# Sorted rows that carry x, an addition in SBUF on GpSimd, and a plain scatter of the results

**Profile.** The page is one execution under the profiler, slowest core; times in us unless marked ns, Lnnn a source line. Parts: engine busy times, 40 slices in busy tenths (PEclk is TensorE's granted clock), DMA queues, the critical chain, the costliest instruction groups (busy, mean ns, idle before and its releaser), DMA issues.

```text
span 227.9 us, 4740 instructions
## 1 busy us (share of the span) xinstructions
PE 192.5 (84%) x1544; PEld 148.8 (65%) x1544; DVE 121.0 (53%) x460; ACT 109.6 (48%) x271; POOL 94.8 (42%) x116
## 2 busy tenths in 40 slices
PE   7999692997999998799998997777687999999910
PEld 3973231896899997565766873655276989798800
DVE  1945941533142337978998849788577454111000
ACT  3445558444445476532323475464543545455400
POOL 4000027776343075471000000766162877777870
PEclk9999979799999999999999999955779999999985
DMA  7993314479557353114999910212532354432120
GB/s 178 366 390 119 92 49 150 139 245 352 189 155 240 131 174 83 47 46 161 387 380 380 367 39 0 91 50 86 214 85 47 50 72 51 70 50 37 15 16 3
DMA packets 26863, 33.02 MB, mean 145 GB/s; under 512 B 3512, under 2 KB 17976, under 8 KB 26840
## 3 DMA queue, kind: packets, MB, share of 16 engines
q1 hardware_dynamic: 18192, 26.05, 33.0%
q0 software_dynamic: 5072, 4.68, 11.5%
q10 hardware_dynamic: 3576, 2.00, 3.3%
HBM read 11.13 MB, written 15.23 MB: 116 GB/s over the span
## 4 chain that ended last, share of the span: by engine, by line
PE 50%; DMA 15%; DVE 13%; issue 6%; POOL 5%; ACT 5%; SPq 2%; POOLq 1%; DVEq 1%
PE bank L1169 12%; PE bank L1107 4%; DMA ringX<-rows 4%; DMA ring<-table 3%; PE bank L1127 3%; POOL w1f L396 3%; PE bank L1156 3%; DMA out<-ybuf,ringX 3%; PE bank L1157 3%; PE bank L1158 3%; PE bank L1102 2%; PE bank L1233 2%; PE bank L1235 2%; PE bank L1234 2%; POOL out L422 2%
## 5 line engine op out<-in xcount | busy, mean ns | idle before, releaser
L1169 PE MATMUL bank<-ring,act 128*128 128x128 f32 x304 | 44.0, 288 | 0.0
L422 POOL DMA_INDIRECT out<-ybuf,ringX x23 | 36.2, 1574 | 15.5 <-ACT ybuf L490 7.8
L389 POOL DMA_INDIRECT ringX<-rows,idx x23 | 22.8, 990 | 41.8 <-DMA rows<-xn 28.6
L861 DVE TENSOR_TENSOR xl<-bank,xh 128x128 f16<-128x128 f32 x46 | 13.2, 290 | 47.7 <-ACT xh L462 47.6
L1169 PEld LDWEIGHTS bank<-ring,act 128*128 128x128 f32 x304 | 36.8, 191 | 2.5
L415 POOL DMA_INDIRECT rows<-pay,pos x16 | 15.9, 992 | 50.4 <-DVE pos L793 39.3
L468 ACT ACTIVATE act<-bank 128x512 f32<-128x512 f32 x46 | 27.5, 597 | 17.1 <-PE bank L1158 14.1
L1156 PE MATMUL bank<-xh,ring 128*128 128x128 f16 x152 | 29.8, 230 | 3.6 <-DMA ring<-table 1.9
L1157 PE MATMUL bank<-xl,ring 128*128 128x128 f16 x152 | 29.8, 231 | 0.0
L1158 PE MATMUL bank<-xh,ring 128*128 128x128 f16 x152 | 29.7, 230 | 0.0
L462 ACT CAST xh<-bank 128x128 f16<-128x128 f32 x46 | 12.1, 264 | 31.7 <-PE bank L1144 31.7
(11 more groups left out here) (226 smaller groups left out, 404.2 us busy)
## 6 DMA issues: line engine op xcount, KB each, us to landing
rows<-padrow SPq DMA_DIRECT2D x4, 2080.0 KB, 16.1
ring<-table SPq DMA_DIRECT2D x13, 512.0 KB, 4.2
w1f<-w_in SPq DMA_DIRECT2D x4, 512.0 KB, 7.8
table<-w_in SPq DMA_DIRECT2D x4, 512.0 KB, 10.9
ringX<-rows SPq DMA_DIRECT2D x23, 65.0 KB, 1.9
sorted_y<-ybuf ACTq DMA_DIRECT2D x7, 192.0 KB, 3.2
x<-x_in SPq DMA_DIRECT2D x4, 256.0 KB, 5.4
rows<-xn SPq DMA_DIRECT2D x4, 256.0 KB, 2.3
```

The costliest lines, as they stand in the source:

```text
L389: nc.gpsimd.indirect_dma_start(out=ringX[:, n % RX, 0:D], out_offset=None, in_=rows0, in_offset=bass.IndirectOffsetOnAxis(ap=idx[:, n:n + ...
L422: nc.gpsimd.indirect_dma_start(out=out, out_offset=bass.IndirectOffsetOnAxis(ap=ringX[:, n % RX, D:D + 1].bitcast(U32), axis=0), in_=ybuf[ ...
L1169: last = nc.tensor.matmul(o, act[:, n % RING, c * P:(c + 1) * P], weights_of(n)[1][:, c * P:(c + 1) * P], start=False, stop=(c == HC - 1))
```

**Old kernel.**

| | before |
|---|---|
| median of 3 runs (lowest, highest) | 233.25 us (232.73, 237.4) |
| profiled execution: own time, span | 230.02 us, 227.9 us |
| TensorE busy, over the span | 192.5 us (84%) |
| VectorE, ScalarE, GpSimd busy | 121.0, 109.6, 94.8 us |
| TensorE busy from 176 to 216 us (second expert stage) | 39.25 of 40 us, granted clock 1.00 |
| granted clock from 150 to 166 us | 0.60 |
| DMA over the span | 33.02 MB, mean 145 GB/s |
| of it the fill of the regions | 4 x 2080 KB, issued from 105.2 us on |
| last result scatter starts on GpSimd, after ScalarE's last result at 217.26 us | 219.70 us |

**Reference program.**

```python
x = x + 0.5 * ffn(layernorm(x))      # top-1 of 8 experts, hidden 512
x = x + attention(layernorm(x))      # linear attention with RoPE, a 5-tap convolution, a gate
x = x + 0.5 * ffn(layernorm(x))      # the same experts again

def ffn(x):
    probs = softmax(x @ Wr + br)
    top, e = max(probs), argmax(probs)
    h = gelu(x @ W1[e] + b1[e])
    return (h @ W2[e] + b2[e]) * top
```

**Change tried.** The sorted row grows from 130 to 258 floats: normalized row, token number, weight, x. x itself now lives in that buffer, so that the row scatter takes it along. In the second stage GpSimd adds x, read from the tile's row buffer, to the tile's result in SBUF and scatters the sum to `out` without adding; the store of x to `out` and GpSimd's wait for it are gone. The fill of the regions is gone too. In its place SyncE writes 128 pad rows behind the last row of each region, at an address held in a register, each write between two row loads; the first fixed tile's load waits for all eight. Each region is 128 rows longer. To make room, four scratch tiles of the attention stage move into a part of `w1f` that is free by then.

```diff
-PAY = D + 2
-REGION = TOKENS
+PAY = 2 * D + 2
+REGION = TOKENS + P
...
-        x = sb("x", [P, NB, D])
+        pay = sb("pay", [P, NB, PAY])
+        x = pay[:, :, D + 2:PAY]
...
-        padrow = sb("padrow", [P, PADROWS, PAY])
+        padrow, padtab = sb("padrow", [P, PAY]), sb("padtab", [P, EXPERTS], I32)
...
-        t1, t2, t3, t4 = (sb(f"t{i}", [P, STEP]) for i in range(4))
+        t1, t2, t3, t4 = (w1f[:, EXPERTS // 2 + i, :] for i in range(4))
...
             sp.wait_ge(pads_set, 1)
-            for t in range(NB // 2, NB):
-                sp.wait_ge(back_done[t], 16)
-            flat = padrow[:].rearrange("p k w -> p (k w)")
-            for c in range(4):
-                sp.dma_start(rows1[0:PADBASE, :].rearrange("(e c p k) w -> c p e (k w)", e=EXPERTS, c=4, k=PADROWS)[c],
-                             flat[:, None, :].to_broadcast([P, EXPERTS, PADROWS * PAY])).then_inc(cleared, 16)
-            sp.dma_start(rows1[PADBASE:ROWS1, :].rearrange("(b p k) w -> p b (k w)", p=P, k=PADROWS),
-                         flat[:, None, :].to_broadcast([P, 2, PADROWS * PAY])).then_inc(cleared, 16)
-
-            for a in range(4):
-                sp.wait_ge(x_updated, a + 1)
-                sp.dma_start(out[a * STEP:(a + 1) * STEP, :].rearrange("(t p) d -> p t d", p=P), x[:, 4 * a:4 * a + 4, :]
-                             ).then_inc(out_set, 16)
+            sp.dma_start(rows1[PADBASE:ROWS1, :].rearrange("(b p) w -> p b w", p=P), padrow[:, None, :].to_broadcast([P, EXPERTS, PAY])
+                         ).then_inc(spare_rows, 16)
+
+            def write_pads(e):
+
+                r = sp.value_load(padtab[0:1, e:e + 1], min_val=0, max_val=PADBASE)
+                sp.dma_start(rows1[bass.ds(r, P), :], padrow[:]).then_inc(padded, 16)
+
...
-            for i in range(EARLY, NT):
-                if i == FIXED:
+            sp.wait_ge(spare_rows, 16)
+            for i in range(EARLY, FIXED):
+                load_rows(NT + i)
+                if i == FIXED - EXPERTS:
                     sp.wait_ge(fixed_ready, 1)
+                if i >= FIXED - EXPERTS:
+                    write_pads(i - FIXED + EXPERTS)
+            sp.wait_ge(padded, 16 * EXPERTS)
+            for i in range(FIXED, NT):
                 load_rows(NT + i)
-            sp.wait_ge(out_set, 64)
...
-            pool.wait_ge(cleared, 16 * 5)
...
-            pool.wait_ge(out_set, 64)
             for i in range(NT):
                 n = NT + i
                 pool.wait_ge(y_copied, n + 1)
+                nc.gpsimd.tensor_tensor(ybuf[:, i % RY, :], ybuf[:, i % RY, :], ringX[:, n % RX, D + 2:PAY], ALU.add).then_inc(y_summed, 1)
+                pool.wait_ge(y_summed, i + 1)
                 nc.gpsimd.indirect_dma_start(
                     out=out, out_offset=bass.IndirectOffsetOnAxis(ap=ringX[:, n % RX, D:D + 1].bitcast(U32), axis=0),
-                    in_=ybuf[:, i % RY, :], in_offset=None, bounds_check=TOKENS - 1, oob_is_err=False,
-                    compute_op=ALU.add).then_inc(added[i % RY], 16)
+                    in_=ybuf[:, i % RY, :], in_offset=None, bounds_check=TOKENS - 1, oob_is_err=False).then_inc(added[i % RY], 16)
...
-                nc.vector.tensor_tensor(rowtab[:, FIXED:NT], take[:], base, ALU.add).then_inc(fixed_ready, 1)
+                nc.vector.tensor_tensor(rowtab[:, FIXED:NT], take[:], base, ALU.add)
+                nc.vector.tensor_copy(padtab[:], run[:]).then_inc(fixed_ready, 1)
```

More of the change, by code:

```diff
@@ L26 @@
 BPARTS = 3 * EXPERTS
-PAY = D + 2
-REGION = TOKENS
+PAY = 2 * D + 2
+REGION = TOKENS + P
 PADBASE = EXPERTS * REGION
 ROWS1 = PADBASE + EXPERTS * P
-PADROWS = 4
 STEP = 512
@@ L145, in program @@
         xn = sb("xn", [P, NB, D])
-        pay = sb("pay", [P, NB, PAY])
         xrT = sb("xrT", [P, 4, STEP])
@@ L222, in program @@
         pay_ready, pos1_ready = sem("pay_ready"), sem("pos1_ready")
-        cleared, fixed_ready = sem("cleared"), sem("fixed_ready")
+        spare_rows, padded, fixed_ready = sem("spare_rows"), sem("padded"), sem("fixed_ready")
+        y_summed = sem("y_summed")
         scattered = [sem(f"scattered{g}") for g in range(3)]
-        out_set = sem("out_set")
         w_landed = [sem(f"w_landed{s}") for s in range(RW)]
@@ L379, in _ @@
             pool.wait_ge(pool_step, 1)
-            nc.gpsimd.memset(padrow[:, :, D:D + 1].bitcast(I32), TOKENS).then_inc(pads_set, 1)
+            nc.gpsimd.memset(padrow[:, D:D + 1].bitcast(I32), TOKENS).then_inc(pads_set, 1)
             pool.wait_ge(head_loaded, 16)
@@ L919, in times_table @@
             def times_table(product, b, c):
-                return nc.vector.tensor_tensor(two(product[:]), two(bank[b][:]), cf[:, None, c:c + SEQ].to_broadcast(seq3), ALU.mult)
+                return nc.vector.tensor_tensor(two(product), two(bank[b][:]), cf[:, None, c:c + SEQ].to_broadcast(seq3), ALU.mult)
             def rope_q(a):
@@ L929, in rope_q @@
                 v.wait_ge(q_used, a + 1)
-                nc.vector.tensor_tensor(qr[:, a % 2, :], t1[:], t2[:], ALU.add).then_inc(qr_ready, 1)
+                nc.vector.tensor_tensor(qr[:, a % 2, :], t1, t2, ALU.add).then_inc(qr_ready, 1)
             def rope_k(a):
@@ L944, in rope_k @@
                 for half in range(2):
-                    last = nc.vector.tensor_tensor(halves(t4[:], half), halves(bank[2][:], 1 - half),
+                    last = nc.vector.tensor_tensor(halves(t4, half), halves(bank[2][:], 1 - half),
                                                    sine[:, None, :, half, :].to_broadcast([P, 2, SEQ // DK, DK // 2]), ALU.mult)
@@ L950, in rope_k @@
                     v.wait_ge(kv_ready, a)
-                nc.vector.tensor_tensor(kr[:], t3[:], t4[:], ALU.add).then_inc(kr_ready, 1)
+                nc.vector.tensor_tensor(kr[:], t3, t4, ALU.add).then_inc(kr_ready, 1)
             def low_attention(a):
```

**Outcome.**

| | before | after |
|---|---|---|
| median of 4 runs (lowest, highest) | 233.95 us (232.73, 237.40) | 241.80 us (238.12, 243.27) |
| profiled execution: own time, span | 230.02, 227.9 us | 238.12, 236.3 us |
| GpSimd busy | 94.8 us | 91.7 us |
| DMA | 33.02 MB | 27.58 MB |
| TensorE, first to last second-stage output product (start to start) | 45.8 us | 50.1 us |

What follows compares the result with a forecast made beforehand. TensorE was taken to bound the second expert stage; -0.9 landing, -0.7 waits, +0.4 first load, +0.5 pads, -0.2 last scatter gave -0.9 us, or 232.35 us. Predicted 232.0 us, range 228.5 to 236.0.

Steps and rivals of the forecast that it cites:

- the removed fill of the regions and the store of x: Ahead of the second expert stage: the 8.3 MB fill and store of x lie off the path; removing them buys nothing.
- a semaphore handover between addition and scatter: On GpSimd in the second expert stage, before each result scatter's DMA: some 0.2 to 0.3 us.
- its pace: GpSimd per tile in the second expert stage: about 1.9 us against 1.86, unchanged and still under TensorE's 2.03.
- The addition itself: GpSimd adding x, 128 elements per partition, ahead of each result scatter: about 0.4 us, an estimate.
- The landing of the result scatter: Second expert stage: falls from 3.3 us to about 2.4 with the plain scatter; last landing counted as -0.9 us.
- The waits for row loads: TensorE in the second expert stage: waits shrink by 0.7 us, among the least certain terms.
- The last scatter: End of the second expert stage: its issue gains about 0.2 us, 0.97 + 0.4 + 0.25 against 1.56, lag behind TensorE kept.
- The pads: Eight pad writes between row loads on one queue, roughly 1 us of issue each: TensorE may wait 0.5 us.
- The row loads of twice the size: Second expert stage: loads of 130 KB instead of 65 take 0.3 to 0.5 us more than 1.9 us to land.
- At the start of the stage: First row load of the second expert stage: the wider load adds 0.4 us on the path.
- The strongest way to the other side: Second expert stage: addition and handover cost 1 us, GpSimd 2.3 us a tile, pads delay loads: 239 us; slower over 2%: 0.11.

**Why the prediction was wrong.**

The main cause of the slower time is the addition of x on GpSimd ahead of each result scatter. With the wait behind it, it costs 7.5 us of the 7.65 us by which the stretch from the last row scatter to the last result scatter grew (51.2 to 58.85 us): with the addition and its wait left out the stretch was 51.2 us again. The pad writes between row loads cost another 2.0 us, and the plain scatter with wide rows gave 1.9 us back (49.3 us with neither addition nor pads). Each stretch is that of one profiled execution. The addition's share shows in the whole times too: 1.046 of the time before with the addition and no pad writes, 1.001 with neither.

Point by point:

- The prediction said that the removed fill of the regions and the store of x would buy nothing, since no part of the chain waited for them. Nothing in the runs speaks against it: the last row scatter started between 168.5 and 176.4 us in the five kernels with a fill and between 167.1 and 177.3 in the five without. Over all of them it went with the clock: where it started at 167 to 170 us, the granted clock from 150 to 170 us was 0.60 to 0.82, and where it started at 174 to 177, 0.50 to 0.53. Why the clock differed is not shown.
- The step that failed: a semaphore handover between addition and scatter of "some 0.2 to 0.3" us, and with it "about 1.9 us" a tile for GpSimd, its pace "unchanged and still under TensorE's 2.03". No row showed such a handover. The wait is 0.79 us at every tile. It is the same with an addition of one element, so it is not a part of the addition's length. With the addition's 0.48 us and the scatter's 0.99 it makes about 2.28 us a tile, although the 0.30 us between two scatters, which the 1.9 held as well, fell away, as the addition starts at once behind a scatter. The trace of before held a sign of it: a result scatter that GpSimd took up at once started 0.78 to 0.87 us after the end of ScalarE's result, while 0.30 us, the figure that I leaned on, is the gap between two scatters of which the second waits for nothing.
- The addition itself was sized well: 0.41 to 0.54 us against 0.4. The Trainium skill, "GPSIMD Engine Reference", section 3.1, puts a two-input addition at about 2.6 cycles an element; with that page's 1.2 GHz, 128 elements are an estimated 0.28 us, and the traces agree: one element took 0.18 to 0.23 us and 128 took 0.41 to 0.54, which is 0.2 to 0.35 us more. Its section 2.1 says that an instruction's completion gates what waits on its semaphore and not the next GpSimd instruction; the traces agree, since an addition started at once behind a scatter while each scatter stood 0.79 us behind the addition it waits for.
- The landing of the result scatter was said rightly, in direction and size: 2.3 us (median with neither addition nor pads) against 3.3 before, where 2.4 was said. From the last scatter's start to the end 0.6 us were won, not 0.9.
- The waits for row loads were to shrink by 0.7 us. TensorE's stage grew by 4.3 us instead. The sum priced the landing but not that a pace above 2.03 us makes each scatter later than the last: the delay from a result to its scatter went from 0.8 us to as much as 2.5 us in the stage, and it holds a row buffer for which a load waits. That such a delay stalls TensorE is shown by the kernel that adds x one tile ahead, without pad writes: GpSimd has time over, but scatters start 2.8 us or more after their results, and TensorE's stage is 53.2 us with 4.9 us of waits for row loads, where it is 45.1 us with 0.5 us of them with a one-column addition and a delay of 1.1 to 1.3 us. Part of the difference is the lower clock behind such waits.
- The last scatter was to start 0.2 us closer to its result. That does not follow from the prediction's own terms: 0.97 + 0.4 + 0.25 is 1.62 us, not less than 1.56. It starts 5.15 us after it instead of 2.07. The last three tiles come every 1.24 us, so GpSimd's lag is its pace against 1.24, not against 2.03: 0.9 us with 1.3 us a tile, 2.07 with 1.86, 2.9 with 2.0, and 5.15 with 2.28 and what had gathered before.
- The pads were priced at 0.5 us and cost 2, and not steadily: with the addition cut to one column it was 5.5 us, where the last pad's landing took 3.63 us. The issue of about 1 us each was right, but a row load takes 1.1 us of the same queue: 2.2 us a pair, above TensorE's 2.03 for eight tiles, and then the first fixed tile waits for the last pad's landing, 1.9 us. In the profiled execution TensorE stood 1.6 us there, and behind it the clock was at its lower level, mean 0.81 from 197 to 206 us, which cost some 1.4 us more at the next tile. Without the addition the stall was 1.2 us and no such drop followed.
- The row loads of twice the size land in 2.1 us instead of 1.9; 0.3 to 0.5 us more was said. At the start of the stage 0.4 us was to be lost for it; from the last row scatter to the first output product it was 0.2.

The strongest way to the other side was named with its mechanism, an addition and handover of 1 us, 2.3 us a tile for GpSimd, pad writes that hold up the loads, and 239 us. In kind that is what happened, with 1.27 us, 2.28 us a tile and 241.8 us. Slower by over 2% was given a chance of 0.11, and the range ended at 236.

**What to carry to other kernels.**

Price an operation that is put between two others on one engine with the wait behind it, and take that from a row in which the second one really waits for a semaphore, not from the gap of a free-running sequence. Then compare the engine's whole period per tile, waits included, with the period of the engine that bounds the stage, and with the faster one of its last tiles: busy shares fell here while GpSimd became the slowest. Where a ring buffer is released by the last step of the chain, hiding a handover by working one tile ahead lengthens the buffer's hold, and can cost more than the handover.

**What the runs showed of the hardware.**

- On GpSimd a DMA that waits for an addition of the same engine starts 0.79 to 0.81 us after its end, whether the addition has 1 or 128 elements of a partition; a DMA that waits for nothing unfinished starts 0.30 us behind the last one. An addition behind a DMA starts at once.
- An indirect scatter of 128 rows of 512 bytes holds GpSimd for 1.55 to 1.61 us with an add in the DMA and for 0.98 to 1.00 us without, and lands 3.3 and 2.3 us after its issue (medians).
- SyncE spends 1.1 us on each transfer with an address from a register, of which the DMA issue is 0.34 us and the load of the register 0.27 us (the changed kernel, 190 to 196 us).
